# Splitting an attention layer by halves of its queries, and laying the later half over the gate and up products of the earlier one

## The diff under test

Attention is cut by queries. First the 8 early rows of all heads (128 steps, keys 0 to 1023), then W_o, residual and norm of the first 1024 tokens in 8 row tiles. Then the 8 late rows of all heads (256 steps); between its steps TensorE does 1376 of the 2816 gate and up products of the first half, each a unit of 16 products into one bank of 512 columns, starting 12 steps in. The late steps have two score banks in place of three, and one bank for values. The values of a group start 12 steps (early) or 13 steps (late) after its last score step, two products a step. The probabilities are divided by GpSimd in place of VectorE. GpSimd also issues the weight loads, in the order of its program; the loads of Q, K and V come from SyncE, and V of all heads is now stored to memory and loaded again per head for the late rows. W_o of the second half is done after the gate and up products of the first, as four column chunks of 512 for 8 row tiles, from weight pieces loaded once more, with the residual chunk added and stored, and the norm done on reloaded chunks during the following down chunk. Early values are copied out by VectorE, late ones by ScalarE. The rest of the feed-forward block keeps its order; silu and the product with up work on 512 columns instead of 1024.

```diff
+STEPS = [(h, i, 0) for h in range(NH) for i in range(8)]
+NS0 = len(STEPS)
+STEPS += [(h, i, c) for h in range(NH) for i in range(8, 16) for c in range(2)]
 NSTEP = len(STEPS)
+NG0 = 2 * NH
 NG = 4 * NH
...
+NU = 4 * NHC
+UA = 96
+LEAD = 12
+MIXED = 1376
+LAG0, LAG1 = 12, 13
+FACT, SCALE = 2, 4
+
+
+def bank_of(u):
+
+    return 5 + u % 3 if u < UA else u % 8
+
+
+def unit_before(u):
+
+    same = [w for w in range(u) if bank_of(w) == bank_of(u)]
+    return same[-1] if same else -1
+
+
+def plan_values(first, end, lag, per):
+
+
+    follow, out, queue = {}, {}, []
+    todo = [g for g in range(NG) if first <= LAST[g] < end]
+    s = first
+    while todo or queue or s < end:
+        while todo and (LAST[todo[0]] + lag <= s):
+            g = todo.pop(0)
+            queue += [(g, kb) for kb in range(4 * group_at(g)[1] + 4)]
+        follow[s] = queue[:per]
+        queue = queue[per:]
+        for g, kb in follow[s]:
+            if kb == 4 * group_at(g)[1] + 3:
+                out[g] = s + 1
+        s += 1
+    return follow, out, s
+
+
+AV0, OUT0, END0 = plan_values(0, NS0, LAG0, 2)
+AV1, OUT1, END1 = plan_values(NS0, NSTEP, LAG1, 2)
+
+UNITS = {NS0 - 1: 0}
+for _s in range(NS0, END1 + 2):
+    if _s < NSTEP:
+        UNITS[_s] = max(0, _s - NS0 - LEAD + 1) * MIXED // (NSTEP - NS0 - LEAD)
+    else:
+        UNITS[_s] = UNITS[_s - 1] + 6
...
+        def score_bank(s):
+            return SP4[s % 3] if s < NS0 else SP4[s % 2]
+
+        def value_bank(g):
+            return BK[6 + g % 2] if g < NG0 else BK[4]
...
+            def transposes(g):
+                h, j = group_at(g)
+                for i in range(4 * j, 4 * j + 4):
+                    q.wait_ge(gN, 4 * g + i % 4 + 1)
+                    if i % 4 == 0:
+                        if g < NG0 and h >= 2:
+                            q.wait_ge(pO, g - 3)
+                        elif g >= NG0 + 2:
+                            q.wait_ge(pO, g - 1)
+                    s = dT0[j, h % 2] if g < NG0 else dT1[i - 8]
+                    q.dma_start_transpose(
+                        probs_t(g)[:, 0:i + 1, (i % 4) * 128:(i % 4) * 128 + 128],
+                        probs(h, i)[:, :]).then_inc(s, 16)
...
-            def head_loads(h):
-                p, odd = h // 2, h % 2
-                if h >= 2:
-                    g.wait_ge(pS, LAST[4 * (h - 2) + 3] + 1)
-                lo, hi = (qr_d, qn_d) if odd else (qn_d, qr_d)
-                g.dma_start(Qt[odd][0:64, :], lo[p, 0:64, :]).then_inc(dQ[odd], 16)
-                g.dma_start(Qt[odd][64:128, :], hi[p, 64:128, :]
-                            ).then_inc(dQ[odd], 16)
-                r = 64 * odd
-                g.dma_start(Kt[odd][r:r + 64, :], k_d[p, r:r + 64, :]
-                            ).then_inc(dK[odd], 16)
...
+            def divide(gi):
+
+                h, j = group_at(gi)
+                g.wait_ge(vG, gi + 1)
+                for i in range(4 * j, 4 * j + 4):
+                    for c in range(1 if i < 8 else 2):
+                        k0, k1 = chunk_keys(i, c)
+                        n = g.tensor_scalar(
+                            probs(h, i)[:, k0:k1], probs(h, i)[:, k0:k1],
+                            nrm[:, gi % 4, c, i % 4:i % 4 + 1], 1.0,
+                            ALU.mult, ALU.mult)
+                    n.then_inc(gN, 1)
...
+            for s in range(NS0, END1 + 1):
+                for gi in range(NG0, NG):
+                    if s == LAST[gi] + SCALE:
+                        divide(gi)
+                for u in units_ended(s):
+                    loads_after(u)
             g.wait_ge(pO, NG)
...
+            def unit_product(n):
+
+                U, kc = divmod(n, 16)
+                hf, u = divmod(U, NU)
+                hc, b = U // 4, u % 2
+                bank = BK[bank_of(u) if hf == 0 else u % 8]
+                if kc == 0:
+                    if u == 0 and hf == 0:
+                        t.wait_ge(dYb[0], 64)
+                        t.wait_ge(dYb[1], 64)
+                    elif u == 0:
+                        t.wait_ge(dYt, 128)
+                    if u % 4 == 0:
+                        t.wait_ge(vWg, hc + 1)
+                    elif u % 4 == 2:
+                        t.wait_ge(vWu, hc + 1)
+                    unit_bank(U)
+                wt = gw[hc % 2] if u % 4 < 2 else uw[hc % 2]
+                m = t.matmul(bank, wt[:, kc * 128:(kc + 1) * 128],
+                             yT[:, kc, b * 512:b * 512 + 512],
+                             start=kc == 0, stop=kc == 15)
+                if kc == 15:
                     m.then_inc(pU, 1)
...
+            for s in range(END0):
+                if s < NS0:
+                    scores(s)
+                for g, kb in AV0[s]:
+                    if (g, kb) == (NG0 - 1, 0):
+                        out_projection(0)
                     values(g, kb)
-            out_projection(0)
-            for g, kb in AV_AFTER[NSTEP]:
-                values(g, kb)
-            for ti in range(1, NTT):
+            for ti in range(1, 8):
                 out_projection(ti)
-            for hf in range(2):
-                gate_up(hf)
-                for e in range(4):
-                    if hf == 1 and e == 3:
-                        down_last()
-                    else:
-                        down(hf, e)
+            for s in range(NS0, END1):
+                if s < NSTEP:
+                    scores(s)
+                for g, kb in AV1[s]:
+                    values(g, kb)
+                for n in range(UNITS[s - 1], UNITS[s]):
+                    unit_product(n)
+            for n in range(UNITS[END1 - 1], 16 * NU):
+                unit_product(n)
+            for e in range(4):
+                chunk(0, e)
+            for e in range(4):
+                chunk(1, e)
+            for n in range(16 * NU, 32 * NU):
+                unit_product(n)
+            for e in range(3):
+                chunk(2, e)
+            last_chunk()
...
-            def scale_row(h, i):
-
-                gi = 4 * h + i // 4
-                if i % 4 == 0:
-                    v.wait_ge(vG, gi + 1)
-                for c in range(1 if i < 8 else 2):
-                    k0, k1 = chunk_keys(i, c)
-                    n = v.tensor_scalar(P[h, i][:, k0:k1], P[h, i][:, k0:k1],
-                                        nrm[:, gi % 4, c, i % 4:i % 4 + 1], None,
-                                        ALU.mult)
-                n.then_inc(vNo, 1)
```

More of the change, by code:

```diff
@@ L30 @@
 SMALL = 0
[L31 to L50, removed]
+HR = 2560
+HT = HR + 49152
+YR = HR + 90112
+CR = YR + 32768
+C = CR + 32768
+GU = (C, C + 8192)
+GS = C + 16384
+QB = (C + 18432, C + 36864)
+KB = (C + 20480, C + 24576)
+VB = (C + 28672, C + 32768)
+DW = C + 20480
+SD = C + 45056
+PE0 = (C, C + 2560)
+PO0 = (C + 5120, C + 11776)
+TE0 = (HR + 65536, HR + 69632)
+TO0 = (HR + 73728, HR + 81920)
+Q0B = (C + 49152, C + 51200)
+PE1 = HT
+TE1 = HT + 10752
+TO1 = HT + 23040
+PO1 = C + 38912
+Y1B = (C + 38912, C + 43008)
+XN = HR + 65536
 FILLS = [("c", 0, "a"), ("x", 0, "a"), ("ka", 0, "v"), ("kb", 0, "v")]
@@ L151 @@
[L151 to L173, removed]
@@ L251, in build_program @@
[L251 to L260, removed]
+        qns = at("qns", HR + 61440, [128, 8 * 512], BF16)
+        qrs = at("qrs", HR + 69632, [128, 8 * 512], BF16)
@@ new lines, in build_program @@
+        PT = {}
+        for b in range(2):
+            PT[0, b] = at("PTe0_%d" % b, TE0[b], [128, 4, 512], BF16)
+            PT[1, b] = at("PTo0_%d" % b, TO0[b], [128, 8, 512], BF16)
+        PT1 = [at("PTe1", TE1, [128, 12, 512], BF16),
+               at("PTo1", TO1, [128, 16, 512], BF16)]
+        P0, P1 = {}, {}
+        for b in range(2):
+            for i in range(8):
+                off = (PE0 if i < 4 else PO0)[b]
+                off += 256 * sum(r + 1 for r in range(i // 4 * 4, i))
+                P0[b, i] = at("P0_%d_%d" % (b, i), off, [128, (i + 1) * 128], BF16)
@@ L261, in build_program, with probs, probs_t @@
+        for i in range(8, 16):
+            off = PE1 if i < 12 else PO1
+            off += 256 * sum(r + 1 for r in range(i // 4 * 4, i))
+            P1[i] = at("P1_%d" % i, off, [128, (i + 1) * 128], BF16)
+        def probs(h, i):
+            return P0[h % 2, i] if i < 8 else P1[i]
+        def probs_t(g):
+            h, j = group_at(g)
+            return PT[j, h % 2] if g < NG0 else PT1[j - 2]
+        wob = [at("wob%d" % k, HR + 4096 * k, [128, E], BF16) for k in range(16)]
         xn = [at("xn%d" % i, XN + 8192 * i, [128, E], F32) for i in range(3)]
@@ L328, in build_program, with piece_slot, wait_piece_used, wait_row_transposed @@
         dRs = [sem("dRs%d" % i) for i in range(4)]
[L330 to L335, removed]
+        dYs = [sem("dYs%d" % i) for i in range(8)]
+        def piece_slot(q, e, p):
+            if q == 2 and e == 3 and p >= 6:
+                return dwx[p - 6], dDx[p - 6], 16
+            n = piece_no(q, e, p)
```

(149 more changed lines are left out.)

945 lines of the change are left out of this document (481 added, 464 removed).

## The program it belongs to

```python
c_kv = x @ W_dkv
x_dq = x @ W_dq
k_rope = _apply_rope(x @ W_kr, cos, sin)
q_nope = jnp.einsum('bsk,hkc->bhsc', x_dq, W_qc)
q_rope = _apply_rope(jnp.einsum('bsk,hkr->bhsr', x_dq, W_qr), cos, sin)
k_nope = jnp.einsum('bsk,hkc->bhsc', c_kv, W_uk)
v = jnp.einsum('bsk,hkd->bhsd', c_kv, W_uv)
score = q_nope . k_nope + q_rope . k_rope          # 64 + 64 wide
score = jnp.where(causal, score, -jnp.inf)
attn = jax.nn.softmax(score / math.sqrt(d_h), axis=-1)
out = (attn @ v, heads side by side) @ W_o
x = _layernorm(x + out)
gate = _silu((wq_gate - 128) * s_gate applied to x)  # 2048 -> 5632
up = (wq_up - 128) * s_up applied to x               # 2048 -> 5632
x = _layernorm(x + (wq_down - 128) * s_down applied to gate * up)
```

## The kernel as it stood

| what | value |
|---|---|
| measured time, median of 3 (range) | 3153.5 us (3091.02 to 3441.88) |
| time of the profiled execution | 3077.42 us |
| its span, slowest core | 3075.9 us |
| projections, until the first scores | 0 to 156 us |
| attention, until the first W_o product | 156 to 956 us |
| W_o of 16 row tiles | 956 to 1184 us |
| first gate product | 1193 us |
| TensorE busy, share of the span | 2582.3 us, 84% |
| VectorE, ScalarE, GpSimd busy | 36%, 20%, 8% |
| granted TensorE clock, mean of a core | 0.898 to 0.910 |

### One profiled run, no edit

One profiled execution on the slowest core, in us unless ns is written; L12 is line 12 of the kernel. 1 busy time (PEld: TensorE's weight loads), 2 busy tenths in 40 slices (PEclk: granted clock), 3 DMA queues, 4 the chain that ended last, 5 costly groups with the idle time before them and its releaser, 6 DMA issues.

```text
span 3075.9 us, 32294 instructions; the slowest of 8 cores (3040.8 to 3075.9 us)
## 1 busy us (share of the span) xinstructions
PE 2582.3 (84%) x11456; PEld 1128.4 (37%) x11456; DVE 1108.6 (36%) x1912; ACT 625.0 (20%) x1156; POOL 243.2 (8%) x395
## 2 busy tenths in 40 slices
PE   5854544554547998999999999999999999999978
PEld 2311111221113443444444444444444444444433
DVE  2565665566654453221111113223321111112234
ACT  2454554454542111000000000000210000000000
POOL 3500000000000000000000000001100000000000
PEclk9966666666768999999999999999999999999989
DMA  9656666657567757444444456557964444426576
GB/s 166 179 96 113 113 128 98 118 109 128 108 116 149 208 189 198 88 76 76 76 77 78 79 96 130 130 122 129 205 148 76 76 77 78 78 43 130 121 151 188
DMA packets 425662, 364.53 MB, mean 119 GB/s; under 512 B 330784, under 2 KB 351264, under 8 KB 421280
## 3 DMA queue, kind: packets, MB, share of 16 engines
q0 software_dynamic: 54384, 172.58, 33.6%
q1 hardware_dynamic: 371120, 189.89, 25.8%
HBM read 379.76 MB, written 62.91 MB: 144 GB/s over the span
## 4 chain that ended last, share of the span: by engine, by line
PE 73%; DMA 14%; SPq 5%; DVE 4%; issue 3%; POOL 0%; ACT 0%; DVEq 0%; POOLq 0%; ACTq 0%
PE SA L722 10%; PE SD L735 10%; PE SC L722 10%; PE SB L735 10%; PE SD L678 6%; SPq L363 5%; DMA PTe<-P 4%; DMA PTo<-P 4%; PE SD L764 4%; PE SC L764 4%; PE SA L764 4%; PE SB L764 4%; PE SA L697 2%; PE SB L697 2%; PE SC L697 2%
## 5 line engine op out<-in xcount | busy, mean ns | idle before, releaser
L722 PE MATMUL SA<-yT,gw 128*128 128x512 bf16 x1408 | 313.9, 381 | 9.0 <-DVE gw L1026 9.0
L735 PE MATMUL SB<-yT,uw 128*128 128x512 bf16 x1408 | 311.1, 379 | 0.0
L735 PE MATMUL SD<-yT,uw 128*128 128x512 bf16 x1408 | 311.1, 379 | 0.0
L722 PE MATMUL SC<-yT,gw 128*128 128x512 bf16 x1408 | 311.1, 379 | 0.0
L678 PE MATMUL SD<-PTo,V 128*128 128x512 bf16 (+3 forms) x384 | 136.7, 500 | 95.5 <-DMA PTo<-P 95.5
L722 PEld LDWEIGHTS SA<-yT,gw 128*128 128x128 bf16 x1408 | 138.2, 98 | 177.8 <-issue 13.7
L678 PE MATMUL SD<-PTe,V 128*128 128x512 bf16 (+3 forms) x256 | 85.5, 476 | 140.4 <-DMA PTe<-P 140.4
L722 PEld LDWEIGHTS SC<-yT,gw 128*128 128x128 bf16 x1408 | 138.0, 98 | 165.9
L735 PEld LDWEIGHTS SD<-yT,uw 128*128 128x128 bf16 x1408 | 137.7, 98 | 166.2
L735 PEld LDWEIGHTS SB<-yT,uw 128*128 128x128 bf16 x1408 | 137.7, 98 | 166.3
L1038 DVE TENSOR_SCALAR dw<-dw 128x2048 bf16<-128x2048 bf16 x83 | 56.6, 692 | 382.5 <-DMA dw<-wd 382.5
(11 more groups left out here) (203 smaller groups left out, 2986.5 us busy)
## 6 DMA issues: line engine op xcount, KB each, us to landing
gw<-wg POOLq DMA_DIRECT2D x88, 512.0 KB, 6.0
uw<-wu POOLq DMA_DIRECT2D x88, 512.0 KB, 6.0
dw<-wd POOLq DMA_DIRECT2D x83, 512.0 KB, 7.5
xn<-xn SPq DMA_DIRECT2D x16, 1024.0 KB, 6.8
y_d<-xn SPq DMA_DIRECT2D x16, 1024.0 KB, 4.3
zy<-y_d SPq DMA_DIRECT2D x64, 256.0 KB, 10.0
z_d<-zy SPq DMA_DIRECT2D x48, 256.0 KB, 4.1
rl<-z_d SPq DMA_DIRECT2D x48, 256.0 KB, 5.7
```

The source lines that it names most:

```text
L722: m = t.matmul(Pg[:, b * 512:b * 512 + 512], gw[n % 2][:, kc * 128:(kc + 1) * 128], yT[:, kc, b * 512:b * 512 + 512], start=kc == 0, stop= ...
L735: m = t.matmul(Pu[:, b * 512:b * 512 + 512], uw[n % 2][:, kc * 128:(kc + 1) * 128], yT[:, kc, b * 512:b * 512 + 512], start=kc == 0, stop= ...
```

## Measured

Faster: a run takes 4.1% less time than it did.

The changed kernel takes 2958.7 us (2955.6 to 2964.8, four runs); the ratio to the kernel before is 0.9593, with a 95% interval of 0.9551 to 0.9635. It is faster, by less than half of what was forecast (2810 us, range 2690 to 2950 us), and the time lies just above the range. The chip has a slower state that hits some executions of any kernel; the times and ratios measured here are those of executions outside it, while the medians that the texts of expectations quote (2883.5 and 3037.9 us) include such ones.

The account below looks back on a forecast made before the run. No engine was taken to bound attention, but a chain of waits through division, SyncE transposes and their landing, which 296 us of products would fill. Terms of 165, 180, 110, 600, 1587, 110 and 30 summed to 2782; seams made 2810 us (2690 to 2950).

Parts of the forecast that it names:

- Early attention: Attention of the 8 early rows: 180 us for 16 heads, from GpSimd divisions 11.4 us and transposes about 10 us a head.
- Late attention: Attention of the late rows with 1376 products between steps: 37 us a head, 600 us, DMA engines needed most.
- the sum: All predicted stage times of the changed kernel added up: 2782 us, before a little for seams and spread between cores.
- The term of 37 us: Late attention per head: transposes 17 us, weight blocks 17 us, with Q, K and V about 38 us, part overlapping.
- The stages behind: The rest after attention and W_o: 1883 us before, less 296 us of products moved into late attention, 1587 us.
- W_o of the second half as chunks: W_o for the second half in column chunks: 110 us, and 30 us of waits for its weights and residual loads.
- the 30 us added for that: Waits for weights and residual loads in W_o of the second half, 30 us on top of its 110 us.
- The rival that GpSimd's divisions would be twice as dear as the addition: Divisions at 4.9 ns an element, late heads 64 us, early 23, about 3380 us; chance of slower by over 2%: 0.07.
- W_o of the first half: W_o between early and late attention: half of 228 us, put at 110 us.
- the projections: Projections and the V store, listed first among the terms: 165 us.
- the products left: Gate and up products of the first half not moved into late attention, at 0.215 us each, within the 1587 us.

## Afterwards

### Why the prediction was only half right

The forecast was 2810 us, 9% below the 3084 us of the kernel before, for the reason that products would fill the waits of attention. The kernel took 2958.7 us, 4.1% less, and the runs show that reason. What failed are the sizes of three terms. Early attention was put at 180 us and took 245. Late attention was put at 600 us, by the most loaded engine instead of the chain of waits, and took 700. The norm that moved into the first down product stood in no term and cost some 56 us.

**The main cause of the outcome.** Between the steps of the late attention TensorE now does gate and up products. With all DMA transposes made plain copies, which leave the blocks untransposed, the changed kernel takes 2882.4 us, and with no product between the late steps 3036.2 us: the overlap is worth 154 us. The kernel before, on plain copies, takes 3009.9 us (one execution), so everything else in the change, the halves, the divisions on GpSimd and W_o in chunks, costs some 26 us together. These parts were not measured one by one; by the traces attention as a whole is as long as before (726 against 722 us), and TensorE waits 57 us for weights in the first down product. Without the products the late attention takes 545 us, with 1376 of them 688 us, and they need 296 us by themselves. Part of it is the clock: the granted clock of the late attention was 0.76 without the products and 0.91 with them, between the levels of 1.2 and 2.4 GHz, where TensorE paused less; attention's own products kept TensorE busy 358 us without and 297 us with them. The overlap was measured on plain copies only; on transposes the change as a whole gains as much as on copies (125 and 127 us).

**Early attention, 180 us in the sum, took 245 us.** This is a mis-sized term. The sum took GpSimd's divisions as the bound, at 11.4 us a head, and gave the SyncE queue about 10 us. GpSimd was busy 102 us of the stage, 6.4 us a head, since a division has one input where the row that it was sized from has two: 0.80 ns an element against 2.47 (the two rows differ in input type too, which no run separates). By the Trainium skill, "GPSIMD Engine Reference", section "4.1 Engine selection", elementwise work on GpSimd is about twice as slow as on VectorE with two inputs and roughly at line rate with one; in this trace the 1024 elements of a row took GpSimd 1136 ns, and VectorE 479 ns in the kernel before, so with one input too GpSimd was 2.4 times slower than VectorE. The queue was the one that mattered: issuing 8 transposes and three loads a head filled 234 of its 245 us, 14.6 us a head. A transpose held it 1.12 us at least, 1.33 us in the mean with the DMA engines at 0.67, and 1.95 us while V is stored and W_o is loaded and the engines are full. With plain copies, issued in 0.49 us at least, the stage fell to 195 us, with the DMA share at 0.94.

**Late attention, 600 us for 1376 products in the sum, took 700 us for 1496.** The 120 more products are 26 us; 74 us are the miss. The step that failed is the choice of what bounds the stage: the prediction named the DMA engines as what needs most, 37 us a head after some overlap. They were busy 0.77 of the stage, 34 us a head, and TensorE waited for landing probabilities 10 us only. It waited 67.4 us, nearly once a head, for ScalarE to empty the one bank of values, and 44 us for exponentials. Moving that copy ahead of the exponential and the silus in ScalarE's program, and nothing else, took 55 us off (2882.4 to 2827.1 us). And ScalarE had new work that no term counted: exp and silu alternate, so it loads a function table 44 times, 1283 ns each, 56 us. With exp in place of silu in the first half (the silu left out) the kernel took 2839.1 us, 43 us less. The Trainium skill, "ScalarE: Activation LUTs", section "What ACT_TABLE_LOAD costs", gives the same 1283 ns, and the trace agrees; it adds a drain of about 1380 ns to each switch, which the trace does not show (a load ends at 862.41 us and the next activation starts at 862.43 us). The rule of that page, section "Table sets: the hidden batching unit", is to batch calls by table set. The sum had put ScalarE at 21 us a head, and it was busy 22.6 us: the busy time was right, but these microseconds lie in the loop from a score to the next one in the same bank, of which there are only two. A third score bank, or a second bank for values, was not tried.

The term of 37 us also held an error, and luck. It counts a weight block as 27.5 us of products; a block is 64 products of 0.215 us, 13.8 us, so the weights need 8.7 and not 17 us of the DMA engines a head, and these some 30 us in all, as much as TensorE. By the same rule the late stage would then have stood at about 480 us (30 by 16), and the miss on its 1376 products would have been 194 us in place of 74: much of what the sum forgot was made up for by the block counted twice.

**The stages behind, 56 us.** The sum gave 1587 us to the two product stages and the two down products, as before less 296 us; it had no term for the norm of the second half, which moved from its own stage into the first down product. VectorE waits there for reloads from memory, one row tile at a time (68.5 us), ahead of the subtraction that readies the down weights, and TensorE stands still for 57.8 us. With the reloads four row tiles ahead in 12 buffers, on plain copies, its wait fell from 51.0 to 31.2 us and the kernel from 2882.4 to 2863.5 us. What remains is by the trace ScalarE's wait for its stores, mixed with weights that land late, and was not tested.

**What held.** W_o of the second half as chunks cost 111 us, with no wait for its weights; the 30 us added for that were not needed. The rival that GpSimd's divisions would be twice as dear as the addition is refuted by their 0.80 ns. From the 2782 us of the sum to the span of 2954 us it is 172 us: 65 more for early attention, 100 for late attention (74, and 26 for the 120 products), 7 for W_o of the first half and 56 behind, less 9 for the projections (156 us), 29 for the chunks, and 18 for the products left, which took 292 us where about 310 stood.

### What to carry to other kernels

When work is laid between the steps of a loop on one engine, add up the loop of every other engine as a chain and not as a busy time: each bank or buffer that it goes through, what stands before the freeing instruction in that engine's program, and what the new neighbour costs there, such as a change of function table. Put the instruction that frees the scarcest bank first in its engine's step. Count a queue that issues DMAs as an engine too, by the time that each issue holds it. When a stage moves, take along the waits of all engines in it and look at what is now behind them in program order.

### What the runs showed of the hardware

- The issue of one DMA transpose held the SyncE queue for 1.12 us at least; a plain DMA of the same pieces held it 0.49 us at least. In the changed kernel the longest issue was 7.8 us before 300 us, with a DMA share of 1.03 (full), and 2.3 us from there to 400 us, with a share of 0.67.
- VectorE stood still behind a whole run of GpSimd's divisions. In the changed kernel VectorE starts the subtraction on new gate weights while GpSimd is in a run of eight divisions, and ends it 0.54 us after that run; the next maximum and exponential are late by it, with a table load between them, and TensorE waits 5.62 us (start, duration, instruction):

```profile
562.62 8.13 POOL L680 TENSOR_SCALAR P<-P,nrm 128x1024 bf16<-128x1024 bf16 x8
563.90 7.39 DVE L1227 TENSOR_SCALAR gw<-gw 128x2048 bf16<-128x2048 bf16 x1
573.70 0.48 PE L829 MATMUL SB<-K,Q 128*128 128x384 bf16 x1 [5.62 <-ACT P L1057]
```

The maximum that VectorE took of a score bank at 562.76 us, beside the same divisions, had its usual 1.23 us. The subtractions of the gate weights (least, median, longest in ns), in the late attention of the changed kernel and, on plain copies with no product between the late steps, behind the late attention, where GpSimd has done its divisions:

```profile
L1227 DVE TENSOR_SCALAR gw<-gw x25: 673/695/7393, 525.4 to 1214.6; 128x2048 bf16<-128x2048 bf16 x25
L1229 DVE TENSOR_SCALAR gw<-gw x42: 673/675/872, 1003.6 to 1577.4; 128x2048 bf16<-128x2048 bf16 x42
```

In the late attention two subtractions of gate weights and one of up weights took over 7 us, and most others their usual 0.7 us. The Trainium skill, "SBUF — State Buffer", section "Who interferes with whom", has these two engines share a pair of ports, which one holds for a whole instruction while the other is blocked. The trace fits it, except that the block lasted through the rest of a run of instructions; that the ports are the cause was not tested by itself.
